# A gather ring of 32 places and 32-tile loop turns in the weighted aggregation of a graph kernel

## What was changed

The light stage uses 32 places for gathered rows and 32 semaphores for their landing, and takes 32 tiles per loop turn. One-hots stay at 16 places and PSUM at four banks, both now addressed modulo. The window starts are still loaded 16 at a time, twice a turn. The number of turns is now the last bucket's end, plus 31, shifted right by 5.

```diff
 def aggregate(nc, m, a, name, table, idx, iters, weight):
-    off, NQ = m.off, U // G
-    g = m.gather[:, 0:U * D].rearrange("p (t d) -> p t d", d=D)
-    with phase(nc, name, f"landed*{U} idx_ready used onehot equal added dve") as (S, block):
+    off, NQ, NH = m.off, U3 // G, U // G
+    g = m.gather[:, 0:U3 * D].rearrange("p (t d) -> p t d", d=D)
+    with phase(nc, name, f"landed*{U3} idx_ready used onehot equal added dve") as (S, block):
 
         def loop(eng, body):
-            with eng.Fori(0, eng.value_load(iters, min_val=1, max_val=BT // U)) as n:
-                body(eng.snap(n * U), eng.snap(n))
+            with eng.Fori(0, eng.value_load(iters, min_val=1, max_val=BT // U3)) as n:
+                body(eng.snap(n * U3), eng.snap(n))
...
             def body(t0, n):
-                for k in range(U):
+                for k in range(U3):
                     q, e = k // G, k % G
                     if e == 0:
                         pe.wait_ge(S["onehot"], n * NQ + q + 1)
                         pe.wait_ge(S["added"], t0 + G * q + G)
-                    pe.wait_ge(S["landed"][k], t0 + 16)
-                    last = nc.tensor.matmul(m.ps[:, q, e * P:(e + 1) * P], g[:, k, :], m.oh[:, k, :], start=True, stop=True)
+                    pe.wait_ge(S["landed"][k], n * 16 + 16)
+                    last = nc.tensor.matmul(m.ps[:, q % NH, e * P:(e + 1) * P], g[:, k, :], m.oh[:, k % U, :], start=True, stop=True)
...
             def onehots(t0, q, made):
-                oh, k = m.oh[:, G * q:G * q + G, :], bass.ds(t0 + G * q, G)
+                oh, k = m.oh[:, G * (q % NH):G * (q % NH) + G, :], bass.ds(t0 + G * q, G)
...
-            for q in range(NQ):
+            for q in range(NH):
                 onehots(0, q, q)
 
             def body(t0, n):
-                start = window_starts(nc, mybir.EngineType.DVE, m, t0, U)
                 for q in range(NQ):
+                    if q % NH == 0:
+                        start = window_starts(nc, mybir.EngineType.DVE, m, t0 + q * G, U)
                     v.wait_ge(S["used"], n * NQ + q + 1 + NQ)
-                    onehots(t0 + U, q, n * NQ + q + NQ)
+                    onehots(t0, q + NH, n * NQ + q + NH)
                     for e in range(G):
                         v.wait_ge(S["added"], t0 + G * q + e + U)
-                        w = m.agg[:, bass.ds(start[G * q + e], WIN)]
-                        V.tensor_tensor(w, w, m.ps[:, q, e * P:(e + 1) * P], ALU.add).then_inc(S["added"], 1)
+                        w = m.agg[:, bass.ds(start[G * (q % NH) + e], WIN)]
+                        V.tensor_tensor(w, w, m.ps[:, q % NH, e * P:(e + 1) * P], ALU.add).then_inc(S["added"], 1)
...
-            for col, u, sh in ((2, U, 4),):
+            for col, u, sh in ((2, U3, 5),):
                 step(V.tensor_scalar(m.small[0:1, col:col + 1], m.ends[0:1, NB - 1:NB], float(u - 1), None, ALU.add))
```

## The computation

```python
def _spmm(vals, rows, cols, x, n):
    gathered = vals[:, None] * x[cols]
    return jax.ops.segment_sum(gathered, rows, num_segments=n)
side = _spmm(vals, rows, cols, emb, n)
light_out = (emb + N_LAYERS * side) / (N_LAYERS + 1)
...
x = _layernorm(x + _L0_gnn_ref(x, edge_index, ...), axis=-1)
x = _layernorm(x + _L1_gnn_ref(x, edge_index, ...), axis=-1)
x = _layernorm(x + _L2_gnn_ref(x, edge_weight, src, dst), axis=-1)   # light
x = _layernorm(x + _L3_gnn_ref(x, edge_index, edge_attr_64, ...), axis=-1)
```

## Where the time went without the edit

| what | value |
|---|---|
| time, median of 3 runs | 6750.89 us (6742.26 to 6752.72) |
| the profiled execution's own time | 6740.91 us |
| its span | 6739.1 us |
| TensorE busy | 58% of the span |
| VectorE busy | 50% |
| GpSimd busy | 45% |
| L360, gathers of the light stage | 816 of them, 773.6 us busy |
| L375, its matmuls | 1632 passes, 642.5 us busy |
| granted TensorE clock from 4400 to 5200 us | 0.50 |

### One profiled run, no edit

How to read it: one execution, slowest core, us unless ns; L and a number is a source line. 1 busy time by engine, 2 the same in 40 slices (tenths; PEclk the granted TensorE clock), 3 DMA queues, 4 the chain that set the end, 5 groups by cost and what they waited for, 6 DMA issues and landing times. The chain is left out here.

```text
span 6739.1 us, 99330 instructions
## 1 busy us (share of the span) xinstructions
PE 3880.3 (58%) x16487; PEld 2291.3 (34%) x16516; DVE 3365.1 (50%) x11091; ACT 1181.6 (18%) x3845; POOL 3047.5 (45%) x3024
## 2 busy tenths in 40 slices
PE   2500610002776677775865999466666467777774
PEld 1300300000111112443433466233333256666663
DVE  5967910003555555443133033544444567777776
ACT  0000000000111110000012022100000155555553
POOL 0027877770000004874750000477777347667660
PEclk9999999999556657987978999555555588999986
DMA  8411111217111114654734765111111234444441
GB/s 135 80 38 48 40 50 53 54 51 23 70 62 70 62 70 159 206 174 163 258 115 144 276 213 169 50 53 52 53 52 53 44 103 126 120 120 121 119 117 29
DMA packets 717323, 672.98 MB, mean 100 GB/s; under 512 B 487544, under 2 KB 616297, under 8 KB 698086
## 3 DMA queue, kind: packets, MB, share of 16 engines
q1 hardware_dynamic: 607446, 442.47, 23.4%
q0 software_dynamic: 109568, 227.77, 12.1%
q10 hardware_dynamic: 144, 1.28, 0.1%
HBM read 528.30 MB, written 142.96 MB: 100 GB/s over the span
## 5 line engine op out<-in xcount | busy, mean ns | idle before, releaser
L487 POOL DMA_INDIRECT gathered<-node_table,idx x576 | 620.1, 1077 | 1190.0 <-ACT idx L475 1028.2
L861 POOL DMA_INDIRECT bucketed_edges<-edge_rows,idx x784 | 826.2, 1054 | 680.4 <-issue 661.5
L1305 POOL DMA_INDIRECT gathered<-node_table_xq,idx x832 | 797.1, 958 | 450.4 <-issue 225.9
L360 POOL DMA_INDIRECT gathered<-node_table,idx x816 | 773.6, 948 | 294.0 <-issue 195.3
L375 PE MATMUL ps<-onehots,gathered 128*128 128x128 f32 x1632 | 642.5, 500 | 434.1 <-DMA gathered<-node_table,idx 433.4
L1215 PE MATMUL ps<-onehots 128*128 128x512 bf16 x1152 | 575.2, 573 | 261.3 <-DVE onehots L1242 250.8
L434 PE MATMUL ps<-gathered,junk 128*128 128x512 f32 x1182 | 603.5, 619 | 124.0 <-DMA gathered<-edge_counts 124.0
L375 PEld LDWEIGHTS ps<-onehots,gathered 128*128 128x128 f32 x1632 | 407.9, 312 | 668.6 <-DMA gathered<-node_table,idx 668.4
L1240 DVE TENSOR_SCALAR onehots<-iota_b,side_rows,bF 128x128 bf16<-128x128 bf16 x722 | 226.8, 314 | 397.2 <-issue 206.8
L1133 PE MATMUL ps<-tabs,ones 49*128 49x416 f32 x4 | 3.1, 938 | 711.0 <-DVE tabs L1088 711.0
L1394 PE MATMUL ps<-Wh,attend_slots 128*128 128x128 f32 x1664 | 370.8, 308 | 48.5 <-issue 45.2
(11 more groups left out here) (354 smaller groups left out, 7237.7 us busy)
## 6 DMA issues: line engine op xcount, KB each, us to landing
gathered<-edge_counts SPq DMA_DIRECT2D x99, 1280.0 KB
edge_counts<-gathered SPq DMA_DIRECT2D x49, 1280.0 KB
gathered<-edge_counts SPq DMA_DIRECT2D x56, 896.0 KB
bucketed_edges<-edge_rows SPq DMA_DIRECT2D x52, 544.0 KB, 11.1
edge_rows<-bucketed_edges SPq DMA_DIRECT2D x208, 128.0 KB
gathered<-edge_counts SPq DMA_DIRECT2D x48, 512.0 KB
side_rows<-edge_counts SPq DMA_DIRECT2D x48, 512.0 KB
gathered<-node_table,idx POOLq DMA_INDIRECT x1392, 2.5
```

The costliest lines, as they stand in the source:

```text
L360: nc.gpsimd.indirect_dma_start(g[:, k, :], None, table, bass.IndirectOffsetOnAxis(m.idx[:, k:k + 1], 0)).then_inc(S["landed"][k], 16)
L487: nc.gpsimd.indirect_dma_start(g[:, k, :], None, a.table, bass.IndirectOffsetOnAxis(m.idx[:, k:k + 1], 0)).then_inc(S["landed"][k], 16)
L861: nc.gpsimd.indirect_dma_start(a.bucketed, bass.IndirectOffsetOnAxis(m.idx[:, k:k + 1], 0), m.erow[:, k, :], None).then_inc(S["scattered"] ...
L1305: nc.gpsimd.indirect_dma_start(g[:, k, :], None, a.table2, bass.IndirectOffsetOnAxis(m.idx[:, k:k + 1], 0)).then_inc(S["landed"][s], 16)
```

## Measured

Change in run time: +0.16%.

The changed kernel takes 6761.22 us (median of 25 runs, 6747.17 to 6775.26) against 6750.24 us (median of 26). The ratio is 1.0016 with a 95% interval of 1.0010 to 1.0022: slower, by 11 us. The profiled execution has a span of 6756.2 us against 6739.1 us.

A forecast was written before the change was run, and what follows sets the result against it. The prediction took GpSimd issuing gathers to bound the light stage, with landings setting its end. It added 26 us for sixteen empty tiles to 6751 us, giving 6777 us, and predicted 6775 us, 8 times in 10 between 6764 and 6786.

The forecast's parts named there:

- the larger ring and the fewer turns remove nothing from the light stage: Light stage: GpSimd's gather issue binds at 1.25 us a tile, 16 places never fill, so the gain is nothing.
- The microsecond allowed for sixteen more semaphores: Sixteen more landing semaphores for the light stage's ring were estimated to cost at most a microsecond or so.
- 816 tiles become 832, and that 16 empty ones cost 26 us: Light stage end: turns of 32 add 16 empty tiles, landing 1.63 us apart, 26 us; 20 us at GpSimd's pace.
- The predicted 6775 us: Whole kernel: the forecast time, 8 times in 10 between 6764 and 6786 us; slower by over 0.2% given 0.90.
- the later stages stay as they are: After the light stage: the later stages, like VectorE's work per tile and the PSUM banks, were said not to change.
- The rival of 6735 us: Light stage: longer steps, about 4 us at its start, and jitter elsewhere vanish with the short ring; faster by over 0.2%: 0.02.

## Looking back

### Why the prediction was wrong

The main cause of the measured outcome, 11 us slower, is two effects of opposite sign. Rounding the light stage up from 816 to 832 tiles costs 24 us: with the tile count alone raised, and 16 places and turns of 16 kept, the kernel took 6775.65 us beside 6751.4 us. The longer code of the light loop moved VectorE's later code by 74 instructions, and this took a pause of 1.5 us out of every turn of the attend stage, the next stage with a loop of gathers: with VectorE's code alone moved that far, and nothing else changed, the kernel took 6718.44 us beside 6750.16 us. In the changed kernel the second effect gave back some 13 us of the 24. That it does so with 832 tiles too is shown by the kernel with 832 tiles and the code of all four engines moved, without the larger ring and the longer turns: 1.0005 times the kernel before, against 1.0032 with 832 tiles alone.

- **That the larger ring and the fewer turns remove nothing from the light stage** was right. GpSimd issues a gather every 1.25 us in both kernels, with the same gap of 0.3 us. The gathers of 832 tiles take 1040.6 us with 32 places and 1040.8 us with 16, and the changed kernel cut back to 16 places took 6762.32 us against its own 6761.22 us. The microsecond allowed for sixteen more semaphores is not seen apart from the noise: the first gather of the stage starts at 4280.9 against 4279.5 us before, and at 4278.9 to 4290.8 us in the other kernels, all with 16 of them.
- **That 816 tiles become 832, and that 16 empty ones cost 26 us because they land at 1.63 us instead of 1.25 us** was right. The light stage grew by 25.5 us in the trace: 19.6 us in the gathers and 5.9 us behind the last of them; the empty tiles landed 1.66 us apart. The predicted 6775 us is what the kernel with only this part takes, 6775.65 us.
- **That the later stages stay as they are** is the step that failed. It was argued from the work, and the work did stay. The code did not stay where it was. The attend stage went from 1125.9 to 1116.9 us with the same instructions. Over all traces it took 1126 to 1135 us in the four kernels where VectorE's attend loop starts at instruction 1492 or 1498 of its built program and has the pause, and 1098 to 1124 us in the six where it starts at 1566 and has none. The diff doubled the body of a loop on four engines, and the profile of the kernel before showed a pause of 3 us, named "issue", at every turn of the attend loop. From these two the risk could be seen, and it was given no term, no rival and no part of the range, whose lower end of 6764 us missed the time by 3 us.
- **The rival of 6735 us**, that longer steps in the light stage were owed to the short ring, was the wrong way to end lower. The gain came from another stage and from no wait on the ring.
- **My first account afterwards** was TensorE's own code place, because the trace before had stalls of 2.2 us on TensorE where the changed kernel had none. With TensorE's code alone moved the kernel took 6753.6 us beside 6751.4 us, and the stalls stayed. With VectorE, ScalarE and GpSimd moved, TensorE's waits named "issue" ahead of these matmuls fell from 84.3 to 42.1 us in all, TensorE unmoved. That TensorE waited there for one-hots that VectorE made late fits its waits put down to them, 70.6 us before and 31.3 us in the changed kernel, but the 2.2 us stalls themselves are named "issue".

VectorE pauses twice in each turn of the attend loop: for over 3 us at the head, and in the kernels that have it for 1.5 us more a few instructions later. That the second pause is a fetch of code is an inference. What shows that it belongs to a place of the instruction stream is that with 4 semaphore increments and 2 branches added ahead of the loop it came 4 instructions earlier, in all 24 turns; the branches left no record in the trace and seem not to count. The Trainium skill, "Runtime: NRT & Kernel Launch", section "Instruction fetch mechanics", says that instruction memory is refilled in blocks of 256 instructions, two blocks on most engines, and that a taken branch to a target outside that window stops execution until the block is fetched. By an estimate from that page's figure, if one block edge is where the pause stands (1503 in the kernel before, then 1759), the loop of 326 instructions lies in three blocks when it starts at 1492 and in two when it starts at 1566. The same section calls the cost of crossing a block mostly hidden; if this is such a crossing, 1.5 us of it are not hidden 11 instructions behind the branch. The first pause does not agree with a window of two blocks: it is 3.2 to 3.4 us (medians) in every kernel, also where the loop would lie in two. The traces do not show the blocks themselves.

What stays open is 10 us or so. Moving the code gave 25 to 32 us with 816 tiles, but 11 to 18 us with 832 (ratios 1.0005, 1.0009 and 1.0016 against 1.0032, each of these gains uncertain by some 9 us), though the second pause is gone in all of them. For the kernel with 832 tiles and moved code alone the shortfall is within the noise; for the changed kernel it is a little more than that. The attend turns come in two lengths, near 41 and 44 us, and the removal of the pause makes the short ones possible without making them sure. The short ones are mostly those in which TensorE's granted clock was 0.98 or more, nearly all of the turn at 2.4 GHz: 41.0 to 41.7 us in all 28 such turns of six traces, against 42.9 to 45.8 us in the 97 turns under 0.935. The changed kernel's trace has 4 of them in 23 turns, that with VectorE's code alone moved 7. What brings the clock down in a turn, and whether it is the cause, was not found.

### What to carry to other kernels

When a loop's tile count is rounded up to its turn, count the empty tiles first: here they were the cost of the change, 24 us, and a ring was deepened that had never been full. Before a change in code size is called neutral, look in later loops for pauses that the profile calls "issue" at the head of each turn. They can come, go or move when code anywhere ahead of them grows, and a few idle instructions on one engine, put where it waits anyway, test that (here they alone made the kernel 0.5% faster).

### What the runs showed that was not expected

- VectorE pauses 3.2 to 3.4 us (medians) at the head of the turns of a loop of 326 instructions. A second pause of 1.5 us a few instructions later goes by where the loop starts: there at 1492 and 1498, absent at 1566.
- 72 semaphore increments and 2 branches that do nothing, in a stretch of 13 us in which VectorE had no work, made the kernel about 32 us faster (ratio 0.9953, 0.9940 to 0.9967).
- Tiles whose 128 row reads all go to one row land 1.66 us apart, against 1.25 us for tiles of mixed rows, which come as fast as GpSimd issues them.
- Kernels without the second pause scatter more: the changed kernel from 6747 to 6775 us, while the kernel before stayed within 6742 to 6760 us in all but one of its 26 runs beside it.
- Without the second pause, a turn of the attend loop with TensorE's granted clock at 0.98 or more took 41.0 to 41.7 us, and one under 0.935 took 42.9 to 45.8 us.
